# A three-layer transformer tower: the second task bias as 16 rows, added by four accumulating DMAs

### What is the reference?

```python
def _L0_ffn_ref(...):                         # x: layer-normed tokens, 16 x 256 x 128
    gh = relu(einsum('bsd,hd->bsh', x, gfc1_w) + gfc1_b)
    g = (einsum('bsh,eh->bse', gh, gfc2_w) + gfc2_b).mean(axis=1)      # 16 x 8
    W1m = W1 + einsum('be,efd->bfd', g, tv_W1)
    b1m = b1 + g @ tv_b1
    W2m = W2 + einsum('be,edf->bdf', g, tv_W2)
    b2m = b2 + g @ tv_b2                      # the second bias: 16 x 128
    lng = ln_g + LN_MERGE * (tv_ln_g - ln_g).sum(axis=0)
    lnb = ln_b + LN_MERGE * (tv_ln_b - ln_b).sum(axis=0)   # the last bias row
    h = relu(einsum('bsd,bfd->bsf', x, W1m) + b1m[:, None, :])
    out = einsum('bsf,bdf->bsd', h, W2m) + b2m[:, None, :]
    res = x + out
    return (res - mu) * rsqrt(var + 1e-5) * lng + lnb

h = h + _attn(_layernorm(h))
h = h + _ffn(_layernorm(h))                   # the kernel's output
```

### Which lines change?

The second bias is computed once as 16 rows (one per sequence, 128 wide) with a single matmul, written to a DRAM scratch tensor twice by SyncE, and added to `x13` by four DMAs that GpSimd issues, each of which broadcasts the rows of four sequences to all partitions and accumulates. GpSimd adds the last bias row to `res2` inside attention two, and six of its eight `tv2` splits move to that stage's tail. `shift_h` becomes two VectorE instructions. One W1 chunk instead of four comes before the biases, and the first hidden matmuls wait for single chunks instead of all 32.

```diff
--- before.py
+++ after.py
@@ -196,7 +196,7 @@
         tvd = early_cols(2 * D)[0:E, :].rearrange("e (k d) -> e k d", k=2)
 
         b2m = z_all[:, 0:NB * D].rearrange("p (b d) -> p b d", b=NB)
-        gbc = z_all[0:E, NB * D:2 * NB * D].rearrange("p (b d) -> p b d", b=NB)
+        b2_dram = nc.dram_tensor("b2_rows", [NB, 2, D], F32, kind="Internal").ap()
         hid2 = z_all[:, NB * D:2 * NB * D].rearrange("p (u f t) -> p u f t", u=2, f=4)
 
         tab_hi = sb("tab_hi", [P, 4, D], F32R)
@@ -230,6 +230,7 @@
         r_s = qk_s[:, :, 0, :]
         ln_s = qk_s[:, :, 1, :]
         o_s = prob[:, :, 0, :]
+        b2row = prob[0:NB, 0, 1, 0:D]
         nmax = sb("nmax", [P, 2, 2])
         rmax = sb("rmax", [P, 2, 2])
         psums = sb("psums", [P, 2, 2])
@@ -320,6 +321,8 @@
             sem(n) for n in ("res_ready", "bn3_ready", "aggr3_ready", "var3_ready", "rstd3_ready",
                              "scaled_ready", "o_ready"))
         stored = [sem("stored_even"), sem("stored_odd")]
+        b2_written = sem("b2_written")
+        mb_added = [sem(f"mb_added{q}") for q in range(4)]
 
         pe_code, peT, ident, avg, diag, merge_c = (
             columns(cst, "const", n) for n in ("pe", "peT", "ident", "avg", "diag", "merge"))
@@ -355,7 +358,7 @@
                 if in_tail:
                     in_tail(i)
 
-        BEFORE_BIASES = 4
+        BEFORE_BIASES = 1
 
         def merge_bank(c):
             return c % 2 if c < 8 else c % 4
@@ -416,6 +419,10 @@
                 after(sp, o_ready, b + 1)
                 sp.dma_start(out[b].rearrange("(k p) d -> p k d", p=P),
                              o_s[:, par, :].rearrange("p (k d) -> p k d", k=2)).then_inc(stored[par], 16)
+
+            sp.wait_ge(biases_ready, 2)
+            for k in range(2):
+                sp.dma_start(b2_dram[:, k, :], b2row).then_inc(b2_written, 16)
 
             with sp.Fori(0, NB // 2) as pair:
                 store(pair * 2, 0)
@@ -672,17 +679,11 @@
             pe.wait_ge(gates_ready, 6)
             for c in range(8, 8 + BEFORE_BIASES):
                 merge_w1(c)
-            pe.wait_ge(gates_ready, 7)
             for c in range(FCH):
-                mm = pe.matmul(bank[6][:, c * NB:(c + 1) * NB], tvb1[:, c * P:(c + 1) * P], gT[:],
+                pe.matmul(bank[6][:, c * NB:(c + 1) * NB], tvb1[:, c * P:(c + 1) * P], gT[:],
                                start=True, stop=True)
-            mm.then_inc(biases_pe, 1)
-            for q in range(4):
-                after(pe, biases_ready, q)
-                for b in range(4):
-                    mm = pe.matmul(bank[4 + q % 2][:, b * P:(b + 1) * P], gbc[:, 4 * q + b, :], tvb2,
-                                   start=True, stop=True)
-                mm.then_inc(biases_pe, 1)
+            pe.matmul(bank[6][0:NB, FCH * NB:FCH * NB + D], gT[:], tvb2, start=True, stop=True)\
+                .then_inc(biases_pe, 1)
             for c in range(8 + BEFORE_BIASES, 16):
                 merge_w1(c)
             pe.wait_ge(mT_ready, NB)
@@ -693,12 +694,13 @@
 
 
             h_b, o_b = bank[0:4], bank[6:8]
-            pe.wait_ge(merged_dve, 32)
-            pe.wait_ge(biases_ready, 5)
+            pe.wait_ge(biases_ready, 2)
 
             def hidden(b, u):
                 after(pe, split_ready, b + 1)
                 for f in range(FCH):
+                    if b < 2:
+                        pe.wait_ge(merged_dve, 29 + 2 * b + f // 2)
                     after(pe, relu2_act, 4 * (b - 1) - (2 if f < 2 else 0))
                     dst = h_b[2 * u + f // 2][:, (f % 2) * T:(f % 2 + 1) * T]
                     w = slice(f * P, (f + 1) * P)
@@ -709,6 +711,8 @@
                         mm.then_inc(hid2_ready, 1)
 
             def project_out(b, u):
+                if b == 0:
+                    pe.wait_ge(merged_dve, 32)
                 after(pe, res_ready, b - 1)
                 for k in range(2):
                     for f in range(FCH):
@@ -1034,8 +1038,10 @@
             def shift_h(b, u):
                 after(dve, rstd1_ready, b + 1)
                 after(dve, n_ready, b - 1)
-                dve.scalar_tensor_tensor(nm1[:, u, :], mv1[:, u, :, 0], -1.0, rs1[:, u, :],
-                                         mult, mult).then_inc(shift1_ready, 1)
+                for k in range(2):
+                    ins = dve.tensor_scalar(nm1[:, u, k:k + 1], mv1[:, u, k, 0:1], rs1[:, u, k:k + 1], -1.0,
+                                            mult, mult)
+                ins.then_inc(shift1_ready, 1)
 
             def add_hn(b, u):
                 after(dve, n_ready, b + 1)
@@ -1128,16 +1134,13 @@
 
 
             gates_dve(1, bank[5])
-            dve.tensor_copy(gbc, gT[:].unsqueeze(2).to_broadcast([E, NB, P])).then_inc(gates_ready, 1)
             for c in range(8, 8 + BEFORE_BIASES):
                 merged(c)
             dve.wait_ge(biases_pe, 1)
             dve.tensor_tensor(b1m[:], bank[6][:, 0:FCH * NB].rearrange("p (c b) -> p c b", c=FCH),
                               fb1.unsqueeze(2).to_broadcast([P, FCH, NB]), add).then_inc(biases_ready, 1)
-            for q in range(4):
-                dve.wait_ge(biases_pe, 2 + q)
-                dve.tensor_tensor(b2m[:, 4 * q:4 * q + 4, :], bank[4 + q % 2][:].rearrange("p (b d) -> p b d", b=4),
-                                  fb2.unsqueeze(1).to_broadcast([P, 4, D]), add).then_inc(biases_ready, 1)
+            dve.tensor_tensor(b2row, bank[6][0:NB, FCH * NB:FCH * NB + D], fb2[0:NB, :], add)\
+                .then_inc(biases_ready, 1)
             dve.wait_ge(gates_ready, 6)
             dve.tensor_copy(gdiag_hi, gdiag[:].rearrange("p b x -> p (b x)")).then_inc(gdiag_split, 1)
             dve.wait_ge(gdiag_split, 1)
@@ -1148,9 +1151,8 @@
 
 
             def residual_d(b, u):
-                if isinstance(b, int) and b == 0:
-                    dve.wait_ge(mb_ready, NB)
-                    dve.wait_ge(hlb_ready, NB)
+                dve.wait_ge(mb_added[b // 4], 16)
+                dve.wait_ge(hlb_ready, b + 1)
                 after(dve, out_ready, b + 1)
                 dve.tensor_tensor(r_s[:, u, :], bank[6 + u][:, 0:T], x13[:, b, :], add).then_inc(res_ready, 1)
 
@@ -1232,8 +1234,8 @@
                                        ALU.subtract).then_inc(lo_pool, 1)
 
             split_x(0, 0)
+            root(0)
             split_x(1, 1)
-            root(0)
             pipeline(pool, [(split_hidden, 2), (skip(2, split_x), 0)], NCH)
             def split_tv2(k):
                 pool.wait_ge(tv2_rounded, k + 1)
@@ -1242,13 +1244,12 @@
 
             split_tv2(0)
             split_tv2(1)
+            pool.wait_ge(bparts_dve, 2)
             root(1)
-            split_tv2(2)
-            split_tv2(3)
-
-            def split_more(b, u):
-                if isinstance(b, int) and b in (1, 3, 5, 7):
-                    split_tv2(4 + b // 2)
+
+            def split_more(i):
+                if NB <= i < NB + 6:
+                    split_tv2(2 + i - NB)
 
             def rstd_h(b, u):
                 held_until(pool, aggr1_ready, b + 1)
@@ -1264,25 +1265,26 @@
                 after(pool, m_ready, b - 1)
                 pool.tensor_tensor(rs2[:, u, :], ve2[:, u, :], nhalf[:, 0:2], ALU.pow).then_inc(rstd2_ready, 1)
 
+            twice = lambda t: t.rearrange("p (k d) -> p k d", k=2)
+
+            def add_bias_row(b, u):
+                after(pool, m_ready, b + 1)
+                pool.tensor_tensor(twice(res2[:, b, :]), twice(res2[:, b, :]),
+                                   lng[:, 1, :].unsqueeze(1).to_broadcast([P, 2, D]), ALU.add).then_inc(hlb_ready, 1)
+
             def keep_m(b, u):
                 after(pool, m_ready, b + 1)
                 pool.tensor_copy(x13[:, b, :], x13_s[:, u, :]).then_inc(m_kept, 1)
 
-            pipeline(pool, [(rstd_h2, 7), (keep_m, 8), (rstd_h, 0), (split_more, 0)], NB)
-
-
-            pool.wait_ge(bparts_dve, 2)
-            pool.wait_ge(h2_ready, NB)
-            pool.wait_ge(m_ready, NB)
-            twice = lambda t: t.rearrange("p (k d) -> p k d", k=2)
-            with pool.Fori(0, NB) as b:
-                pool.tensor_tensor(twice(res2[:, b, :]), twice(res2[:, b, :]),
-                                   lng[:, 1, :].unsqueeze(1).to_broadcast([P, 2, D]), ALU.add).then_inc(hlb_ready, 1)
+            pipeline(pool, [(rstd_h2, 7), (keep_m, 8), (rstd_h, 0), (add_bias_row, 9)], NB, in_tail=split_more)
+
+
             pool.wait_ge(m_kept, NB)
-            pool.wait_ge(biases_ready, 5)
-            with pool.Fori(0, NB) as b:
-                pool.tensor_tensor(twice(x13[:, b, :]), twice(x13[:, b, :]),
-                                   b2m[:, b, :].unsqueeze(1).to_broadcast([P, 2, D]), ALU.add).then_inc(mb_ready, 1)
+            pool.wait_ge(b2_written, 32)
+            for q in range(4):
+                rows = b2_dram[4 * q:4 * q + 4].rearrange("b k d -> (b k d)").rearrange("(o d) -> o d", o=1)
```

(2 more changed lines are left out.)

### What does the profiler show before the change?

The page is one execution under the profiler, slowest core; times in us unless marked ns, Lnnn a source line. Parts: engine busy times, 40 slices in busy tenths (PEclk is TensorE's granted clock), DMA queues, the critical chain, the costliest instruction groups (busy, mean ns, idle before and its releaser), DMA issues. The chain is left out here.

```text
span 299.2 us, 6138 instructions
## 1 busy us (share of the span) xinstructions
PE 268.3 (90%) x1814; PEld 242.2 (81%) x1814; DVE 237.8 (79%) x723; ACT 162.5 (54%) x451; POOL 167.1 (56%) x240
## 2 busy tenths in 40 slices
PE   5999999978999996178889999989899899999991
PEld 4899999966777774057779998979899899999990
DVE  1898888966668867457899999877769729999985
ACT  2165555662646537347789998544000287777640
POOL 1532236113766746564455554236969676888762
PEclk9999999997999999659999999999979999999997
DMA  7994000000000000000000000000000001111111
GB/s 214 375 432 181 2 1 2 1 0 2 0 0 1 2 2 0 0 0 2 1 2 1 1 3 1 3 1 0 2 2 0 0 2 35 38 36 37 37 55 53
DMA packets 6559, 11.44 MB, mean 38 GB/s; under 512 B 504, under 2 KB 5240, under 8 KB 6144
## 3 DMA queue, kind: packets, MB, share of 16 engines
q1 hardware_dynamic: 6528, 11.06, 10.4%
HBM read 8.96 MB, written 2.10 MB: 37 GB/s over the span
## 5 line engine op out<-in xcount | busy, mean ns | idle before, releaser
L848 ACT ACTIVATE z_all<-bank,b1m 128x256 f32<-128x256 f32 x64 | 25.1, 476 | 18.4 <-PE bank L707 18.4
L1192 POOL TENSOR_SCALAR onehot<-z_all,res 128x256 fp32r<-128x256 int32 x16 | 14.8, 928 | 32.7 <-PE bank L465 26.6
L717 PE MATMUL bank<-w2m,z_all 128*128 128x128 f32 x256 | 31.0, 275 | 0.0
L1231 POOL TENSOR_TENSOR hid_lo<-hid_act,hid_hi 128x512 fp32r<-128x512 f32 x16 | 20.7, 1299 | 17.5 <-ACT hid_hi L772 16.5
L717 PEld LDWEIGHTS bank<-w2m,z_all 128*128 128x128 f32 x256 | 29.9, 192 | 0.0
L1176 DVE SCALAR_TENSOR_TENSOR prob<-qk_s,rs,res 128x128 f32<-128x128 f32 x32 | 25.4, 833 | 1.2 <-DVE qk_s L1167 0.7
L1293 POOL TENSOR_TENSOR x_lo<-w1m,x_hi 128x512 fp32r<-128x512 f32 x16 | 21.0, 1312 | 0.0
L705 PE MATMUL bank<-w_hi,x_hi 128*128 128x256 f32 x64 | 19.6, 306 | 0.9 <-DVE w2m L1119 0.8
L984 DVE TENSOR_SCALAR hid_hi<-bank,nbvec 128x512 fp32r<-128x512 f32 x16 | 12.0, 747 | 10.3 <-PE bank L545 9.4
L746 ACT ACTIVATE probT<-bank 128x512 f32<-128x512 f32 x16 | 9.6, 597 | 19.4 <-PE bank L483 19.4
L841 ACT ACTIVATE w_hi<-mT 128x256 fp32r<-128x256 f32 x16 | 6.9, 431 | 23.5 <-DVE w2m L1119 21.7
(11 more groups left out here) (228 smaller groups left out, 933.4 us busy)
## 6 DMA issues: line engine op xcount, KB each, us to landing
tv<-in_tv_W SPq DMA_DIRECT2D x2, 2048.0 KB, 16.5
out<-prob SPq DMA_DIRECT2D x16, 128.0 KB, 1.8
z_all<-in_x SPq DMA_DIRECT2D x1, 1024.0 KB, 8.2
later_in<-in_later SPq DMA_DIRECT2D x1, 647.0 KB
z_all<-in_x SPq DMA_DIRECT2D x2, 256.0 KB, 4.8
z_all<-in_x SPq DMA_DIRECT2D x1, 512.0 KB, 6.2
res<-in_ffn SPq DMA_DIRECT2D x1, 512.0 KB, 9.0
res<-in_tables SPq DMA_DIRECT2D x1, 261.5 KB, 2.8
```

Source lines behind the costliest of these rows:

```text
L717: mm = pe.matmul(o_b[u][:, k * P:(k + 1) * P], hid2[:, u, f, k * P:(k + 1) * P], w2m[:, b, f, :], start=(f == 0), stop=(f == FCH - 1))
L848: act.activation(hid2[:, u, f, :], bank[2 * u + f // 2][:, f % 2 * T:(f % 2 + 1) * T], ACT.Relu, bias=b1m[:, f, b:b + 1]).then_inc(relu2_a ...
L1231: pool.tensor_tensor(hid_lo[:, f, :], hid_act[:, k, :], hid_hi[:, f, :].bitcast(F32), ALU.subtract).then_inc(lo_pool, 1)
```

### What were the times without the change?

| | |
|---|---|
| median of 3 runs | 302.64 us |
| the profiled execution | 300.99 us, its span 299.2 us |
| TensorE matmul busy | 268.3 us (90%), mean granted clock 0.959 |
| VectorE busy | 237.8 us (79%) |
| ScalarE busy | 162.5 us (54%) |
| GpSimd busy | 167.1 us (56%) |

### What did the forecast say?

TensorE was taken to bound the stretch from gates to last stage, VectorE to be nearly full in attention two. 302.6 - 5.0 + 1.8 = 299.4, with a little more from GpSimd's start 299.0 us, between 295.3 and 302.6.

### Did it help?

Change in run time: -1.1%.

The changed kernel takes 298.64 us (median of 4 runs, 297.92 to 299.39), against 302.52 us of the kernel before in the same comparison (4 runs). The ratio is 0.9887, with a 95% interval of 0.9853 to 0.9922: 3.9 us or 1.1% faster. The profiled executions lie closer together than the medians: 300.99 us before (span 299.2), 299.39 us after (span 297.6). The ratios and their intervals leave out runs that took over 1.5% longer than the fastest of the same kernel.

A forecast was written before the change was run, and what follows sets the result against it.

The forecast's parts named there:

- 5.0 us saved behind the gates: Between gates and last feed-forward stage: fewer bias matmuls, half a clock dip and a dropped wait together save 5.0 us.
- 1.8 us lost in attention two: In attention two, the shift as two VectorE instructions instead of one was to cost 1.8 us.
- The main cause: Between gates and last stage TensorE sets the time; sixteen second-bias matmuls of 3.82 us leave its path, one of 0.24 enters.
- 3.6 and 0.70 us: Behind the gates: 3.6 us from fewer second-bias matmuls, 0.70 us from first hidden matmuls not awaiting VectorE's last merge.
- The clock dip: Around the W1 merges behind the gates, avoiding the 0.66 clock returns 1.5 us; half counted, since it may fall elsewhere.
- so little of that should show: I add nothing: In attention two, GpSimd's added bias-row work of 788 ns each, and six splits in the tail, were to cost nothing.
- The shift, predicted at 1.8 us: In attention two, sixteen more instructions at 218 ns would be 3.5 us; as narrower ones perhaps half, 1.8 us.
- a little more: At the start of attention two, GpSimd without two splits may gain a little, taking 299.4 to 299.0 us.
- The accumulating DMAs, predicted to stay hidden: Before the last stage, bias rows exist some 20 us before the first residual needs them, so their landing costs nothing.
- The strongest way to a slower time: DMAs or their issue delay the last stage some 6 us, attention two's tail loses 2 us: 305 us; no separate chance.

The follow-up runs named there:

- the bias part alone: The changed kernel with attention two and the layer before it put back as before, keeping the new second-bias handling and single-chunk waits; 298.0 us, ratio 0.9856.

### Why the time fell by 3.9 us, and where the prediction held

The prediction was 299.0 us, as the sum of 5.0 us saved behind the gates and 1.8 us lost in attention two. The time was 298.64 us, inside the range of 295.3 to 302.6. The main cause was right; one step was not, and it was covered by others that were mis-sized the other way. So the near hit of the total, 0.4 us, is in part luck. The clock had a share in it too: the profiled executions differ by 1.6 us, the medians by 3.9, and at a like mean clock (0.959 to 0.960 before, 0.961 and 0.962 after) single runs took 300.6 to 301.7 us before and 297.9 to 298.7 after, some 3 us less.

**The main cause: TensorE's path from the gates to the last stage is shorter.** Sixteen matmuls of 3.82 us became one of 0.32 us, and the first hidden matmul follows the last merge without the wait of 0.78 us. These two make 4.3 us. With the bias rows, the accumulating DMAs and the earlier first hidden matmuls alone, and attention two as before, the kernel took 298.0 us for 302.47. In its trace the stretch from the second gates to the first residual of the last stage took 27.18 us for 31.77, 4.6 us less, with one slow clock slice in each. How the 4.6 us divide is read from the two traces; no run takes the two terms apart. The prediction had 3.6 and 0.70 us for them.

**The clock dip.** The prediction counted half of 1.5 us as returned. In the profiled pair the stretch is 6.3 us shorter, 1.7 us of it because the dip (granted clock 0.66 in 220 to 225 us before) is gone from there: the same last stage took 27.18 us with such a dip and 25.45 without. But there are slices of 0.82 and 0.84 in 200 to 210 us instead, in the tail of attention two, which took 33.60 us with them and 31.48 without, in a variant with the same splits and row adds there. With the bias part alone the dip stayed in the stretch, at 0.66 in 215 to 220 us. So in the profiled pair it moved, and what it returned in one place it took in the other. The Trainium skill, "TensorE: Matmul & The Clock Gate", Part 1, has a table of two levels for the gate, 1.2 and 2.4 GHz, that is 4 or 8 of every 8 pulses. That fits: the slices of 0.61 to 0.84 are then mixtures of the two levels, and two traces here have a whole slice at 0.50.

**The step that failed: "so little of that should show: I add nothing" for GpSimd's work in attention two.** The argument was that GpSimd was busy in only 16.93 of 30 us and would lose its splits there. It had none to lose in those 30 us (150 to 180): the last split before began at 148.8 us. And idle time of GpSimd was the wrong measure, as its splits and row adds hold some of VectorE's instructions while they run, and VectorE had 0.4 us to spare in those 30. In the tail, where a row add and a split now run back to back, a pair of `vp_s` took up to 1.98 us where it had taken 0.48, and VectorE's next instruction began when the split ended, to the hundredth. In traces with a full clock in the tail it took 28.20 us with neither work there, 28.88 with the row adds, 30.43 with the six splits and 31.48 with both. So of the 5.4 us by which the tail grew, 3.3 are GpSimd's work and 2.1 the dip; the prediction had nothing for either.

With the six splits put back in their old places, nothing else changed, the kernel took 295.66 us, 3.0 us less; its tail had no dip, which is part of that gain. With the splits moved behind attention two it took 296.57 us, the tail the same 28.88 us, but the stretch behind the gates 3.9 us longer, nearly all of it in a lower clock. In the body the row adds cost 0.13 us for each sequence on top of the two shift instructions (4.12 us with them, 3.98 without) and 0.06 us on top of one (31.92 us for 31.44 over eight sequences).

The Trainium skill, "SBUF — State Buffer", section "Who interferes with whom", says that VectorE and GpSimd share one pair of SBUF ports as an exclusive lock, that `tensor_scalar` can take it, and that whichever comes second is blocked for the whole instruction of the first. The trace agrees: of two instructions started within 0.1 us of each other at 182.6 us, VectorE's `tensor_scalar`, 0.28 us long when alone, took 0.75 us and ended 0.1 us after GpSimd's add.

**The shift, predicted at 1.8 us.** Two instructions took 0.33 us together where one took 0.15, and the body of attention two is 1.0 us shorter with one instruction again (31.92 for 32.92 us over eight sequences). Over all sixteen sequences that would be 2.0 us, the predicted size. Without the row adds beside it, though, the second instruction costs less: 31.87 us for 31.44 over eight sequences, or 0.9 us over sixteen. The size was right only together with the work that the prediction had put at nothing. The same edit won something in the ramp: there the single instruction had been held for 1.21 us by a split, as VectorE's line and GpSimd's of the kernel before show:

```profile
127.66 1.21 DVE L1037 SCALAR_TENSOR_TENSOR nm<-mv,rs 128x2 f32<-128x2 f32 x1 [0.68 <-POOL rs L1258]
```

```profile
127.59 1.26 POOL L1240 TENSOR_TENSOR tv_lo<-tv,x_hi 128x512 fp32r<-128x512 f32 x1
```

**The start without two splits, "a little more" in the prediction.** It was 2.2 us: the ramp took 27.73 us for 29.91. With the splits back there it took 28.93, so 1.2 us belong to the splits, and the other 1.0 us is close to what the held shift above had lost (1.21 us for 0.15); no run shows it by itself.

**The accumulating DMAs, predicted to stay hidden.** They did. GpSimd issued the four in 3.78 us from 221.17 us on, and was idle for 6.08 us behind them, so no split waited for the issue:

```profile
221.17 3.78 POOL L1286 DMA_DIRECT2D x<-b_rows  x4 [8.53 <-DMA b_rows<-prob]
231.03 0.74 POOL L1293 TENSOR_TENSOR w_lo<-mT,w_hi 128x256 fp32r<-128x256 f32 x1 [6.08 <-ACT w_hi L845]
```

The last stage, from its first residual to the end, took 56.5 us before and 56.7 after. The strongest way to a slower time, that issue and landing hold up the last stage, did not happen; the loss in the tail of attention two, its second half with 2 us, did, and was larger: 5.4 us in the profiled execution, 3.3 of them without the clock dip.

### What carries over to other kernels?

Before work is moved into GpSimd's idle time, look at what VectorE runs beside it: a `tensor_scalar` or a two-input instruction of VectorE that reads SBUF could be held for as long as a GpSimd split or add ran, while instructions that read PSUM were not (the merge adds took 692 ns each before and after), nor was the `bn_stats` on an SBUF tile (0.28 us beside a split). Two such additions to GpSimd's queue cost a little more together (3.3 us in the tail) than apart (0.7 and 2.2 us). A broadcast add that needs neither matmul nor vector engine can go to an accumulating DMA, if its rows are there some 13 us early (the slowest of the four landed 12.6 us after its issue).

### What did the runs show of the hardware?

- VectorE `tensor_scalar` from SBUF to SBUF, 128x128, took 0.28 us alone and up to 1.31 us beside a GpSimd split of 1.28 us; it ended within 0.1 us of GpSimd's instruction.
- Four accumulating DMAs of 512 KB, each broadcasting 4 KB to 128 partitions, took GpSimd 1.09 to 1.89 us each to issue, landed after 9.3 us in the median and moved 173 to 184 GB/s in 225 to 235 us. The merges beside them kept 692 ns for each VectorE add and 0.12 us for each W2 merge matmul, as before.
- The granted clock fell in different places of the program: in the stretch between the gates and the last stage, in the tail of attention two before it, in both or in neither. TensorE was busy in 5.00 of 5.00 us in the slices of 0.61 and 0.66. What sets it off was not isolated. The effect is as large as the terms of this study: between variants of the same last stage 25.45 us (no dip), 27.18 (one slow slice) and 28.76 or 29.34 (two slow slices) for the stretch behind the gates.
